# One scaled copy of a half tile goes from ScalarE to VectorE in a fused attention and feed-forward kernel

**Profiler page.** How to read it: one execution, slowest core, us unless ns; L and a number is a source line. 1 busy time by engine, 2 the same in 40 slices (tenths; PEclk the granted TensorE clock), 3 DMA queues, 4 the chain that set the end, 5 groups by cost and what they waited for, 6 DMA issues and landing times.

```text
span 1633.7 us, 30839 instructions; the slowest of 8 cores (1605.7 to 1633.7 us)
## 1 busy us (share of the span) xinstructions
PE 1327.3 (81%) x9600; PEld 556.3 (34%) x9719; DVE 979.8 (60%) x1930; ACT 1260.7 (77%) x1414; POOL 136.3 (8%) x167
## 2 busy tenths in 40 slices
PE   2898877976658777887479889899999899978996
PEld 1454323322223322432124334433343334323332
DVE  5688677657543577576475565565744666373434
ACT  4788777876547977987389888888888788899781
POOL 1111000022112000000000010010101000021000
PEclk9899988998978999998799999999999999999998
DMA  8643611174777222121621261352526333036566
GB/s 248 172 127 85 91 40 40 48 110 122 169 189 162 56 49 53 43 53 39 98 53 43 70 106 27 56 56 30 72 24 81 31 53 33 4 107 186 174 187 216
DMA packets 145563, 147.09 MB, mean 90 GB/s; under 512 B 74449, under 2 KB 114385, under 8 KB 144992
## 3 DMA queue, kind: packets, MB, share of 16 engines
q0 software_dynamic: 75584, 49.11, 21.7%
q1 hardware_dynamic: 55136, 87.31, 17.4%
q10 hardware_dynamic: 14688, 8.70, 1.9%
HBM read 136.77 MB, written 46.79 MB: 112 GB/s over the span
## 4 chain that ended last, share of the span: by engine, by line
PE 45%; ACT 17%; DVE 12%; issue 12%; DMA 9%; SPq 2%; ACTq 1%; DVEq 1%; another core or an unknown queue 0%; POOL 0%; POOLq 0%
ACT pt L1603 14%; PE PS L793 10%; PE PB L815 7%; PE PA L815 6%; DMA bx<-x 3%; PE PG L683 3%; DMA a_scr<-bx 3%; PE PG L449 3%; PE PG L668 3%; PE PG L477 2%; PE PG L428 2%; PE PS L732 2%; SPq L1666 2%; PE PG L586 1%; DVE r_q L842 1%
## 5 line engine op out<-in xcount | busy, mean ns | idle before, releaser
L1603 ACT ACTIVATE pt<-PS 128x1024 bf16<-128x1024 f32 x1024 | 1016.1, 1028 | 188.1 <-PE PS L793 160.7
L815 PE MATMUL PA<-pt,vt 64*128 64x512 bf16 x2048 | 547.1, 389 | 13.1 <-ACT osb L1436 5.9
L815 PE MATMUL PB<-pt,vt 64*128 64x512 bf16 x2048 | 548.0, 389 | 0.2 <-PE PB L815 0.2
L793 PE MATMUL PS<-qt,kt 64*128 64x512 bf16 x2048 | 411.6, 393 | 166.1 <-ACT pt L1603 160.7
L793 PEld LDWEIGHTS PS<-qt,kt 64*128 64x128 bf16 x2048 | 110.1, 95 | 432.0 <-issue 380.0
L815 PEld LDWEIGHTS PA<-pt,vt 64*128 64x128 bf16 x2048 | 192.2, 96 | 113.0 <-issue 34.1
L815 PEld LDWEIGHTS PB<-pt,vt 64*128 64x128 bf16 x2048 | 191.0, 97 | 87.6 <-issue 10.5
L842 DVE CAST r_q<-PG 128x512 bf16<-128x512 f32 x96 | 65.8, 685 | 91.2 <-PE PG L428 79.8
L1615 ACT ACTIVATE den<-bx,nmh,r1h 128x512 f32<-128x512 f32 x32 | 26.1, 815 | 86.3 <-DMA bx<-x 77.1
L886 DVE CAST vt<-PG 128x512 bf16<-128x512 f32 x64 | 44.0, 688 | 55.1 <-PE PG L449 52.5
L449 PE MATMUL PG<-wv,ckv 128*128 128x128 bf16 x1024 | 74.7, 226 | 0.0
(11 more groups left out here) (248 smaller groups left out, 1634.0 us busy)
## 6 DMA issues: line engine op xcount, KB each, us to landing
FA<-x SPq DMA_DIRECT2D x32, 512.0 KB, 3.9
bx<-x SPq DMA_DIRECT2D x32, 256.0 KB, 2.8
sg_scr<-bs SPq DMA_DIRECT2D x32, 256.0 KB
a_scr<-bx SPq DMA_DIRECT2D x32, 256.0 KB
mt_scr<-FA SPq DMA_DIRECT2D x32, 256.0 KB
FA<-fw POOLq DMA_DIRECT2D x32, 256.0 KB, 5.4
FA<-fw POOLq DMA_DIRECT2D x8, 1024.0 KB, 11.4
FA<-sg_scr SPq DMA_DIRECT2D x16, 512.0 KB, 6.4
```

The lines of the kernel that those rows point to most:

```text
L793: m = e.matmul(sb_[:, h * 512:(h + 1) * 512], kt[64 * h:64 * h + 64, p % 2, kc * 128:(kc + 1) * 128], qt[64 * h:64 * h + 64, p % 2, qb * 5 ...
L815: m = e.matmul(PB if h else PA, vt[r, p % 2, k, 64 * h:64 * h + 128], pt[r, k % RING, h * 512:(h + 1) * 512], start=(k + cross == 0), stop ...
L1603: e.activation(pt[:, i % RING, :], s_bank(i), AF.Exp, scale=0.125).then_inc(sem["a_ex"], 1)
```

**Timings so far.**

- time, median of 3 runs (lowest, highest): 1637.75 us (1630.62, 1640.93)
- profiled execution, own time: 1635.28 us
- its span on the slowest core (all cores: 1605.7 to 1633.7): 1633.7 us
- TensorE, ScalarE, VectorE busy: 1327.3 us (81%), 1260.7 us (77%), 979.8 us (60%)
- ScalarE's exponentials, 1024 of 128x1024: 1016.1 us
- 190 to 945 us: TensorE, ScalarE, VectorE busy: 559.4, 575.7, 472.2 of 755 us
- mean granted TensorE clock there, in three parts: 0.90, 0.91, 0.91
- the same in 945 to 1200 us: 0.99

**Task.**

```python
xn = _layernorm(x)                                    # x: 4 x 4096 x 1024
s = attn(xn)                                          # 16 heads of 64, all 4096 keys
# ffn: for selected tokens  proc = x2 * w_sel
#      for all other tokens the block returns xn itself
out = jnp.zeros_like(xn).at[bidx, sel_idx].set(proc)
g = _silu(out + xn * (1.0 - sel_mask)[..., None])
x = x + s * g                                         # s contains + xn as its residual
```

**Patch.** VectorE's first piece of a half tile now makes den itself from bx, with a tensor_scalar of the same scale and bias, and then the gate. It waits for the load of bx, for the quotient before and for the half tile before, and, through its own semaphore, for the instruction just issued. ScalarE makes only the tanh into bs; it no longer waits for the quotient and instead waits for the stores of the half tile before.

```diff
         def base(j, k):
 
             if k == 0:
-                e.wait_ge(sem["a_bh"], j + 1)
+                n = j // 2
+                e.wait_ge(sem["dBX"], 16 * (j + 1))
+                if n:
+                    e.wait_ge(sem["v_ot"], n)
+                if j:
+                    e.wait_ge(sem["v_b"], j)
+                e.tensor_scalar(den, bx, r1h[:, n:n + 1], nmh[:, n:n + 1], ALU.mult, ALU.add).then_inc(*c.up(sem["v_own"]))
+                own()
                 e.wait_ge(sem["a_bt"], j + 1)
                 e.scalar_tensor_tensor(bs, bs, 1.0, den, ALU.add, ALU.mult).then_inc(sem["v_bs"], 1)
...
                 n = j // 2
                 e.wait_ge(sem["v_nh"], 1)
                 e.wait_ge(sem["dBX"], 16 * (j + 1))
-                if u:
-                    e.wait_ge(sem["v_ot"], u)
                 if j:
                     e.wait_ge(sem["v_b"], j)
-                e.activation(den, bx, AF.Identity, bias=nmh[:, n:n + 1], scale=r1h[:, n:n + 1]).then_inc(sem["a_bh"], 1)
+                    e.wait_ge(sem["dBS"], 32 * j)
                 e.activation(bs, bx, AF.Tanh, bias=nmh[:, n:n + 1], scale=r1h[:, n:n + 1]).then_inc(sem["a_bt"], 1)
```

More of the change, by code:

```diff
@@ L206 @@
 SEMS = (
-    "a_bh a_bt a_c a_ex a_fex a_fl a_h a_ht a_own a_r a_r1 a_rm a_sin a_th a_un a_zt dA0 dA1 dA2 dA3 dBS dBX "
+    "a_bt a_c a_ex a_fex a_fl a_h a_ht a_own a_r a_r1 a_rm a_sin a_th a_un a_zt dA0 dA1 dA2 dA3 dBS dBX "
     "dC dL1 dL2 dMA0 dMA1 dMK dMT0 dMT1 dMT2 dO0 dO1 dOT0 dOT1 dPB dPC dPS dPW dRB dRW dSG0 dSG1 dST dSTW dTB dUA "
```

**Estimate beforehand.** Between 190 and 945 us neither TensorE nor ScalarE was taken as always busy; they alternate through two score banks. 7 + 8 + 3 - 4 = 14 us off 1637.75 gave 1623.75, predicted 1624 us, 8 in 10 between 1609 and 1638.

**After the run.** Run time went down by 1.3%.

The changed kernel takes 1613.92 us (median of 4 runs, 1609.76 to 1618.95) against 1635.06 us for the kernel before (now 4 runs): a ratio of 0.987, 95% interval 0.9824 to 0.9916. That is 21 us less, between 14 and 29 by the interval. The profiled execution took 1618.95 us; its cores span 1595.8 to 1617.4 us, 1606.6 us in the mean, against 1622.7 us in the mean before.

The account below looks back on a forecast made before the run.

Parts of the forecast that it names:

- The time that leaves ScalarE: At 32 half tiles, 0.71 us less each, 22.7 us at most: 7 us gained after ten load stalls, 8 us elsewhere.
- this wait stays: ScalarE's 77.1 us wait for the load of bx remains, as the tanh needs the same bx at the same place.
- The wait for the quotient: ScalarE stops waiting for the quotient's last piece, 9.2 us in three waits; 3 us counted as gain.
- VectorE's added piece: 32 added tensor_scalar, 14 to 24 us of work, hidden beside the tanh after load stalls, elsewhere delaying evictions; 4 us charged.
- The strongest way to the other side: VectorE's piece falls where TensorE waits for an evicted bank, all 24 us on the path: about 1648 us; slower chance 0.06.

**Why the prediction was right, and which of its terms were not shown.**

The main cause of the 21 us is ScalarE's time in line: one 128x512 activation less at each of 32 half tiles. With an activation of that shape put back alone, and everything else of the change kept, the kernel took 1636.61 us, a ratio of 1.0013 to the kernel before, where the changed kernel on the same chip had 0.9884. Below, the stage is the time from ScalarE's first tanh to the start of its last half tile, in the mean of the 8 cores: 741.1 us before, 727.2 us in two runs of the changed kernel, 742.4 us with the activation put back.

**The time that leaves ScalarE.** The prediction took 0.71 us per half tile, 22.7 us in all, and counted 15 us of it: all of it at ten half tiles where ScalarE had just waited for the load of bx (a load stall), half at the other 22. The structure was right. In the changed kernel the exponential follows the end of a load stall by 0.71 us where it followed by 1.42 us. The activation that was put back costs 0.90 us in line; of the 27.0 us of it that lie in the stage, 15.2 us (56%) lengthened the stage, and 56% of 22.7 us is 12.7 us. The prediction had the two score banks and waiting scores take up the rest. They do so in part, and the load of the next bx takes up another part: with all 32 put back, ScalarE's waits for scores became 8.5 us shorter and its waits for loads 6.0 us. What passes depends on the place. Of 13.5 us put back at the first half tile of each unit, in front of most load stalls, 3.7 us reached the stage: ScalarE's waits for loads became 6.5 us shorter and its waits for scores 4.3 us. Of 13.5 us put back at the second half tile, behind those stalls, 11.7 us reached the stage. With these shares the 0.71 us pass at 16 half tiles of either kind for 10 + 3 = 13 us, against the 15 us that were counted. The load of a bx is issued only when the stores of the half tile before have landed, and these follow VectorE's last piece; a ScalarE that comes earlier waits longer there. The prediction said that this wait stays; it grew from 73.9 us to 81.1 and 80.0 us in the mean of the 8 cores.

The Trainium skill, ScalarE: Activation LUTs, section What ACT_TABLE_LOAD costs, gives an activation 186 ns and 0.833 ns per element, about 93 ns more for each per-partition scale or bias, and 93 ns of overlap with the next. For 512 elements with both this is an estimate of 799 ns and a distance of 706 ns; the trace agrees, with 0.80 to 0.81 us and 0.71 us.

**The wait for the quotient.** The prediction credited 3 us for the 9.2 us in three waits that ScalarE no longer has. This is the term that the runs do not bear out: with the wait put back alone the stage was 723.4 us, against 727.2 us in two runs of the changed kernel. Without the three waits ScalarE arrives earlier at the half tile behind each of them, and waits longer for its load there: on one core 4.6, 1.2 and 19.5 us in the changed kernel, 2.2, 0 and 16.0 us in the kernel before. The time with the wait put back, a ratio of 0.9936 against 0.9884 with overlapping intervals, leaves room for several us, so the 3 us are neither shown nor excluded.

**VectorE's added piece.** 4 us were charged for 14 to 24 us of work. The piece lasts 0.54 us (median), 17 us in all, and made a second time, about 21 us of VectorE's time, it lengthened the stage by 4.2 us, with an uncertainty of some 2 us. The charge fits that, though a second copy is not quite the first: taking the first one away was not tried. The strongest way to the other side, all of VectorE's work on the path and 1648 us, did not come about: behind load stalls the copy runs beside the tanh, and VectorE is busy only 494.3 of the 755 us in which the half tiles are made.

**The sum.** 14 us were predicted; the median moved by 21 us, with an interval of 14 to 29 us, and 1613.92 us lies inside the stated range. A ratio of 0.987 is faster by over 1%, an outcome that was given 0.41, less than the 0.53 for a time within 1%. The stage, one profiled execution each, became 13 to 15 us shorter. The parts measured one by one, 12.7 us for ScalarE, nothing for the wait and 4.2 us off for VectorE, make 8.5 us, some 5 us short of that. The stage means are good to two or three us, and the activation put back is not the one taken out: it is waited for before the tanh and costs 0.90 us instead of 0.71 us in line. So the size of each part is loose by several us, and whether the parts help one another was not tried. One thing that the sum leaves out moved with the gain: TensorE's granted clock between 190 and 920 us, in the mean of the 8 cores, was 0.905 before, 0.913 in both runs of the changed kernel and 0.908 with the activation put back. On TensorE's 575.6 busy us this is worth about 5 us, as an estimate; whether it is a part of the cause or follows from the shorter waits, no run here separates. That ScalarE's activation carries the gain does not hang on it, as the gain went with that activation.

**What to carry to other kernels.**

Time taken off an engine pays from the place where it is taken to the next wait that something else ends. Here 11.7 of 13.5 us counted behind the load waits, and 3.7 of 13.5 us in front of them. A wait that is seen in the trace just ahead of another, later one of the same engine can be worth little by itself: putting back three such waits, 8.8 us, made the later load waits some 7 us shorter and left the stage no longer. An instruction moved to an engine with idle time, partly beside work that it has to wait for anyway, can be cheap: about 21 us more on VectorE cost about 4 us of the stage.

**What the runs showed of the hardware.**

Some of VectorE's tensor_scalar instructions on 128x512 f32 lasted about twice as long when they started while GpSimd was at work. In the kernel before, core 2 (VectorE, then GpSimd at the same time):

```profile
395.36 0.45 DVE L1115 TENSOR_SCALAR FA<-FA,small 128x512 f32<-128x512 f32 x1
395.92 1.06 DVE L1120 TENSOR_SCALAR FA<-FA 128x512 f32<-128x512 f32 x1
...
406.61 0.43 DVE L1120 TENSOR_SCALAR FA<-FA 128x512 f32<-128x512 f32 x1
```

```profile
395.56 1.14 POOL L1835 MEMSET FA<- 128x1024 f32 x1 [6.16 <-DVE FA L1333]
```

In the changed kernel the longest copy on core 2, and GpSimd's row at that time:

```profile
489.04 0.94 DVE L941 TENSOR_SCALAR den<-bx,r1h,nmh 128x512 f32<-128x512 f32 x1
```

```profile
488.82 0.92 POOL L1825 DMA_DIRECT2D FA<-fwq  x1 [5.44 <-PE PG L570]
```

Beside a memset the same instruction took 1.06 us instead of 0.43 us, and beside GpSimd's issue of a DMA 0.94 us instead of 0.54 us. Not every overlap does this. A copy that started 0.21 us ahead of a memset was not longer:

```profile
356.93 0.54 DVE L941 TENSOR_SCALAR den<-bx,r1h,nmh 128x512 f32<-128x512 f32 x1
```

```profile
357.14 1.22 POOL L1758 MEMSET FA<- 128x1024 f32 x1 [5.05 <-DVE FA L1110]
```

Nor was one at 928.52 us (0.54 us), which started during GpSimd's issue of an indirect DMA (927.83 us, 0.99 us long). The Trainium skill, GPSIMD Engine Reference, section Specifications, says that GpSimd shares its SBUF interfaces with VectorE and contends with some VectorE instructions; the two long instructions fit that, though no run here isolated it. The wide bounds that the prediction set for VectorE's copy came from one such coincidence. The copy with two per-partition scalars takes 0.54 us (median), where the one with two constants took 0.43 us undisturbed and a multiply with one per-partition scalar 0.45 us.
